# A graph layer on one core: a load buffer more, scratch buffers merged, and a new order of loads

**Profiler page.** The page is one execution under the profiler, slowest core; times in us unless marked ns, Lnnn a source line. Parts: engine busy times, 40 slices in busy tenths (PEclk is TensorE's granted clock), DMA queues, the critical chain, the costliest instruction groups (busy, mean ns, idle before and its releaser), DMA issues.

```text
span 966.1 us, 15614 instructions
## 1 busy us (share of the span) xinstructions
PE 879.2 (91%) x6236; PEld 815.0 (84%) x6236; DVE 552.0 (57%) x579; ACT 560.0 (58%) x982; POOL 114.6 (12%) x157
## 2 busy tenths in 40 slices
PE   0277898799799999999899999999999999999997
PEld 0177898799799999999899989989988888888885
DVE  5261161131151516325442589789988888888885
ACT  2835406426325373562667676483478877877885
POOL 5010101001000011201222113211000000000000
PEclk9999899999999999999999999999999999999999
DMA  9999999999999999999999997989899999999931
GB/s 344 416 421 421 403 421 420 419 419 419 418 410 410 421 419 422 422 421 420 419 417 421 404 390 267 423 342 357 337 377 400 398 391 389 390 386 391 374 147 44
DMA packets 53368, 370.25 MB, mean 383 GB/s; under 512 B 6048, under 2 KB 6176, under 8 KB 9264
## 3 DMA queue, kind: packets, MB, share of 16 engines
q1 hardware_dynamic: 51984, 364.99, 93.3%
q0 software_dynamic: 1312, 4.26, 1.3%
HBM read 365.04 MB, written 4.19 MB: 382 GB/s over the span
## 4 chain that ended last, share of the span: by engine, by line
PE 82%; DMA 13%; issue 2%; SPq 1%; ACT 1%; DVE 0%; POOL 0%; ACTq 0%; DVEq 0%
PE main_ps L888 45%; PE main_ps L917 11%; PE main_ps L925 11%; PE main_ps L919 11%; DMA block_sb<-adj 7%; DMA block_sb<-rows_adj 6%; PE z_ps L867 1%; PE main_ps L898 1%; PE turn_ps L934 1%; DMA guest_sb<-adj 1%; PE z_ps L861 1%; ACT block_sb L996 0%; SPq L717 0%; SPq L714 0%; DVE total_sb L765 0%
## 5 line engine op out<-in xcount | busy, mean ns | idle before, releaser
L888 PE MATMUL main_ps<-z_sb,block_sb 128*128 128x129 f32 x3360 | 391.2, 277 | 24.5 <-DMA block_sb<-adj 20.9
L888 PEld LDWEIGHTS main_ps<-z_sb,block_sb 128*128 128x128 f32 x3360 | 383.7, 193 | 28.3 <-DMA block_sb<-adj 23.7
L996 ACT ACTIVATE block_sb<-block_sb 128x2048 f32<-128x2048 f32 (+3 forms) x93 | 141.3, 1520 | 170.6 <-DMA block_sb<-rows_adj 170.6
L795 DVE TENSOR_TENSOR low_sb<-block_sb,high_sb 128x1024 fp32r<-128x1024 f32 x174 | 207.1, 1236 | 22.3 <-ACT high_sb L1028 21.6
L1028 ACT ACTIVATE high_sb<-block_sb 128x1024 fp32r<-128x1024 f32 x174 | 173.9, 1050 | 64.2 <-issue 36.0
L765 DVE TENSOR_TENSOR total_sb<-total_sb,main_ps 128x516 f32<-128x516 f32 (+1 forms) x98 | 67.5, 689 | 227.9 <-PE main_ps L888 227.8
L917 PE MATMUL main_ps<-high_sb,zhi_sb 128*128 128x512 f32 x472 | 186.9, 396 | 0.0
L919 PE MATMUL main_ps<-high_sb,zlo_sb 128*128 128x512 f32 x472 | 184.2, 390 | 0.0
L888 PE MATMUL main_ps<-z_sb,guest_sb 128*128 128x129 f32 x1056 | 129.0, 282 | 17.4 <-issue 11.0
L888 PEld LDWEIGHTS main_ps<-z_sb,guest_sb 128*128 128x128 f32 x1056 | 125.9, 198 | 18.8 <-issue 12.3
L925 PE MATMUL main_ps<-low_sb,zhi_sb 128*128 128x512 f32 x472 | 126.8, 390 | 0.0
(11 more groups left out here) (54 smaller groups left out, 459.8 us busy)
## 6 DMA issues: line engine op xcount, KB each, us to landing
block_sb<-adj SPq DMA_DIRECT2D x192, 1024.0 KB, 8.6
block_sb<-rows_adj SPq DMA_DIRECT2D x72, 1024.0 KB, 10.2
guest_sb<-adj SPq DMA_DIRECT2D x64, 1024.0 KB, 8.1
guest_sb<-rows_adj SPq DMA_DIRECT2D x16, 1024.0 KB, 8.8
x_sb<-x SPq DMA_DIRECT2D x16, 256.0 KB, 9.9
out<-y_sb POOLq DMA_DIRECT2D x16, 256.0 KB, 6.5
wT_sb<-wT SPq DMA_DIRECT2D x1, 64.0 KB, 2.6
bias_sb<-b POOLq DMA_DIRECT2D x1, 64.0 KB, 6.9
```

Source lines behind the costliest of these rows:

```text
L795: nc.vector.tensor_tensor(low_sb[slot_of[n]][:, 2 * h:2 * h + 2], slot_ap(slot_of[n])[:, 2 * h:2 * h + 2], high_sb[(2 * k + h) % HALVES][: ...
L888: mm = nc.tensor.matmul(stat_tile(pair, c), tile[:, a, c * P:(c + 1) * P], z_sb[:, j, a], start=first and a == 0 and c % 2 == 0, stop=a == ...
L996: nc.scalar.activation(piece, piece, ACT.Copy, accum_out=pieces_sb[:, s, a, which:which + 1]).then_inc(pieces_done, 1)
```

**Starting point.**

| | before |
|---|---|
| median of 3 runs | 969.62 us (968.88 to 970.72) |
| profiled execution | 968.51 us, span 966.1 us |
| busy: TensorE, VectorE, ScalarE, GpSimd | 879.2, 552.0, 560.0, 114.6 us |
| chain that ended last | TensorE 82%, DMA 13%, issue 2% |
| moved by DMA | 370.25 MB, mean 383 GB/s |
| granted clock of TensorE | 0.991 |

**Computes.**

```python
h = jnp.maximum(_layernorm(x, axis=-1), 0.0)
A_hat = adj + jnp.eye(8192)
d_inv_sqrt = A_hat.sum(axis=1) ** (-0.5)
A_norm = d_inv_sqrt[:, None] * A_hat * d_inv_sqrt[None, :]
out = x + A_norm @ h @ W.T + b
```

**Patch.** The normalized rows, their transpose and the taken products share one buffer (`hand_sb`), the fold of the row sums is written over half of its input, and several small tiles keep two strips rather than sixteen. The room makes an 18th slot. Eleven slots take loads throughout; the last seven hold loads up to the strips in `TAIL_ENDS` and then four high parts and the parts of z for columns 6 to 15. One more guest slot lies over the totals of strips 12 to 15, which are zeroed after it has been used (strip 1); blocks of these four strips are not taken ahead before that. Bands, blocks taken ahead, and the blocks that are split products are chosen anew. Products of kept blocks leave out the column of ones. The diff, cut to its core (the rest renames, waits on the new signals, and passes the same rules to the plan):

```diff
@@ -12,40 +12,41 @@
 EPS = 1e-5
 X_AT = 8
 HALVES = 4
-STAGES = HALVES // 2
 BANKS = 4
 SETS = 2
-BANDS = [6, 4, 3, 1, 3, 2, 3, 1, 3, 1, 1, 2, 1, 1, 0, 0]
-
-AHEAD = [0, 13, 31, 26, 31, 3, 5, 6, 1, 2, 4, 3, 0, 0, 0, 0]
-
-LOWER_DIGITS = [0, 0, 0, 0, 0, 0, 2, 0, 0, 4, 4, 1, 0, 4, 4, 8]
-
-KEPT_DIGITS_FROM = 10
-
-DIGITS_FROM = 4
-DIRECT_FROM = 13
-
-
-ONE_SET_FROM = 8
-LONG_FROM = 7
-KEPT_FIRST, AHEAD_FIRST, MIX = True, False, 0.8
+BANDS = [6, 5, 3, 2, 2, 3, 1, 5, 0, 0, 1, 0, 1, 0, 0, 0]
+
+AHEAD = [0, 13, 30, 36, 17, 7, 5, 1, 0, 0, 2, 4, 3, 0, 0, 0]
+
+LOWER_DIGITS = [0, 0, 0, 0, 0, 0, 0, 0, 1, 0, 0, 0, 0, 3, 5, 6]
+
+KEPT_DIGITS_FROM = 11
+
+DIGITS_FROM = 6
+DIRECT_FROM = 12
+
+
+ONE_SET_FROM = 10
+LONG_FROM = 6
+KEPT_FIRST, AHEAD_FIRST, MIX = True, False, 0.9
+
 ALWAYS = 99
-STAGE_END = 6
-DIGIT_ENDS = [14, 12, 10, 8, 6, 4]
-DIGIT_PAIRS = [14, 12, 10, 8, 6, 4]
-SLOTS = 17
-STAGE_AT = SLOTS - STAGES - len(DIGIT_ENDS)
-SLOT_ENDS = [ALWAYS] * STAGE_AT + [STAGE_END] * STAGES + DIGIT_ENDS
+TAIL_ENDS = [10, 11, 9, 6, 6, 10, 11]
+SLOTS = 18
+TAIL_AT = SLOTS - len(TAIL_ENDS)
+SLOT_ENDS = [ALWAYS] * TAIL_AT + TAIL_ENDS
 GUESTS = [(12, 11), (8, 7), (4, 3)]
 LATE_GUESTS = [0, 4, 8, 12]
+
+
+TOTALS_FROM, TOTALS_END = 12, 1
...
-        for i in range(s + 1, n):
+        for i in range(s + 1, n if s > TOTALS_END else TOTALS_FROM):
             columns = [j for j in range(s) if (i, j) not in taken][:left]
             if columns:
                 ahead[s].append((i, columns))
...
-            add("ACT", ("ln3", s), 2.0, (s - 1, 5), ("scale", s), *([("tz", s - 1)] if s else []))
+            add("ACT", ("ln3", s), 2.0, (s - 1, 5), ("scale", s), *([("zsc", s - 1)] if s else []))
...
-            add("DVE", ("fold", s), 0.8, (s, 0), *[("sum", k) for k in self.summed[s]],
-                *([("rows", s - 1)] if s else []))
+            add("DVE", ("fold", s), 0.8, (s, 0), *[("sum", k) for k in self.summed[s]])
...
-            add("DVE", ("own", s), 0.78, (s, 0), ("rows", s), *before[-1:])
+            add("DVE", ("own", s), 0.78, (s, 0), ("rows", s), ("zero", s // 4), *before[-1:])
...
+        for k in range(n // 4):
+            add("POOL", ("zero", k), 2.0, (0, 0) if k < 3 else (TOTALS_END, 0), ("scale", 0))
...
-                self.add("DVE", ("sum", k), 2.6 + (0.7 if i == j else 0), (i, 3), ("load", k))
+                self.add("DVE", ("sum", k), 2.6 + (0.7 if i == j else 0), (i, 3), ("load", k),
+                         *([("rows", i - 1)] if i else []))
...
+    def digit_half(self, j):
+
+        return HALVES + self.n - 1 - j
...
+        total_at = -(-nc.sbuf_base // 32) * 32
         total_sb = sb("total_sb", [P, NS, TILES, WIDE])
         acc_at = -(-nc.sbuf_base // 32) * 32
         acc_sb = sb("acc_sb", [P, 2 * STRIP])
-        fold_sb = sb("fold_sb", [P, STRIP])
         x_sb = sb("x_sb", [P, 2, TILES, D])
-        h_sb = sb("h_sb", [P, TILES, D])
-        carry_sb = sb("carry_sb", [P, STRIP])
+        hand_sb = sb("hand_sb", [P, STRIP])
...
-        pieces_sb = sb("pieces_sb", [P, NS, TILES, 4])
-        rest_sb = sb("rest_sb", [P, NS, TILES])
+        pieces_sb = sb("pieces_sb", [P, 2, TILES, 4])
+        rest_sb = sb("rest_sb", [P, 2, TILES])
         rows_sb = sb("rows_sb", [P, NS, TILES])
         dinv_sb = sb("dinv_sb", [P, NS, TILES])
-        root_sb = sb("root_sb", [P, NS, TILES])
+        root_sb = sb("root_sb", [P, 2, TILES])
...
-        slot_places += [z_at + first * strip_bytes for first in [g[0] for g in GUESTS] + LATE_GUESTS]
+        slot_places += [z_at + first * strip_bytes for first in [g[0] for g in GUESTS]]
+        slot_places += [total_at + TOTALS_FROM * strip_bytes]
+        slot_places += [z_at + first * strip_bytes for first in LATE_GUESTS]
...
-        high_sb = [nc.alloc_sbuf_tensor_at(f"high{k}_sb", [P, 2, STRIP], F32R,
-                                           offset=block_at + STAGE_AT * slot_bytes + k * (slot_bytes // 2))
+        tail_places = [block_at + TAIL_AT * slot_bytes + k * (slot_bytes // 2) for k in range(2 * len(TAIL_ENDS))]
+        high_sb = [nc.alloc_sbuf_tensor_at(f"high{k}_sb", [P, 2, STRIP], F32R, offset=tail_places[k])
                    for k in range(HALVES)]
...
                 if n == sum_order[s][0]:
                     if s > 0:
-                        dve.wait_ge(folded, s)
+                        dve.wait_ge(rows_summed, s)
                     nc.vector.tensor_tensor(acc_sb[:], halves[:, 0], halves[:, 1], ALU.add).then_inc(sums_done, 1)
                 else:
...
             def fold(s):
                 dve.wait_ge(sums_done, sum_place[sum_order[s][-1]])
-                if s >= 1:
-                    dve.wait_ge(rows_summed, s)
-                nc.vector.tensor_tensor(fold_sb[:], acc_sb[:, 0:STRIP], acc_sb[:, STRIP:2 * STRIP],
+                nc.vector.tensor_tensor(acc_sb[:, 0:STRIP], acc_sb[:, 0:STRIP], acc_sb[:, STRIP:2 * STRIP],
                                         ALU.add).then_inc(folded, 1)
...
-                    mm = nc.tensor.transpose(z_ps[:, a], h_sb[:, a], ident_sb[:])
+                    mm = nc.tensor.transpose(z_ps[:, a], hand_sb[:, a * D:(a + 1) * D], ident_sb[:])
...
+                width = D if n in early_of and early[early_of[n]][3] else WIDE
                 for a in range(TILES):
                     for c in range(TILES):
-                        mm = nc.tensor.matmul(stat_tile(pair, c), tile[:, a, c * P:(c + 1) * P], z_sb[:, j, a],
-                                              start=first and a == 0 and c % 2 == 0, stop=a == TILES - 1,
+                        mm = nc.tensor.matmul(stat_tile(pair, c, width), tile[:, a, c * P:(c + 1) * P],
+                                              z_sb[:, j, a, 0:width], start=first and a == 0 and c % 2 == 0, stop=a == TILES - 1,
...
-                    mm = nc.tensor.matmul(stat_tile(0, c, 1, D), fold_sb[:, c * P:(c + 1) * P], ones_sb[:, 0:1],
+                    mm = nc.tensor.matmul(stat_tile(0, c, 1, D), acc_sb[:, c * P:(c + 1) * P], ones_sb[:, 0:1],
...
-                if s >= 1:
-                    act.wait_ge(h_turned, s)
+                wait_hand_used(act, "zraw", s)
                 for a in range(TILES):
-                    nc.scalar.activation(h_sb[:, a], x_sb[:, s % 2, a], ACT.Relu,
+                    nc.scalar.activation(hand_sb[:, a * D:(a + 1) * D], x_sb[:, s % 2, a], ACT.Relu,
                                          bias=shift_sb[:, s % 2, a:a + 1],
                                          scale=rstd_sb[:, s % 2, a:a + 1]).then_inc(h_ready, 1)
             def copy_h(s):
                 act.wait_ge(h_turned, s + 1)
-                wait_carry_used(act, "zraw", s)
-                nc.scalar.activation(carry_sb[:], z_ps[:].rearrange("p a d -> p (a d)"), ACT.Copy).then_inc(hT_ready, 1)
+                nc.scalar.activation(hand_sb[:], z_ps[:].rearrange("p a d -> p (a d)"), ACT.Copy).then_inc(hT_ready, 1)
...
-                wait_carry_used(act, "turn", g)
-                nc.scalar.activation(carry_sb[:], main_ps[:, bank_of[g]], ACT.Copy).then_inc(products_taken, 1)
+                wait_hand_used(act, "turn", g)
+                nc.scalar.activation(hand_sb[:], main_ps[:, bank_of[g]], ACT.Copy).then_inc(products_taken, 1)
...
-                if s == 0:
-                    for k in range(NS // 4):
-                        nc.gpsimd.memset(total_sb[:, 4 * k:4 * k + 4], 0.0).then_inc(totals_zeroed, 1)
+
+            def zero_totals(k):
+                if k == TOTALS_FROM // 4:
+                    wait_slot_left(pool, SLOTS + len(GUESTS))
+                nc.gpsimd.memset(total_sb[:, 4 * k:4 * k + 4], 0.0).then_inc(totals_zeroed, 1)
...
+                nc.gpsimd.tensor_tensor(root_sb[:, s % 2], row_total(s), dinv_sb[:, s], ALU.mult).then_inc(root_ready, 1)
+                if s in clear_place:
+                    pool.wait_ge(rest_ready, nsum_place[s])
+                    nc.gpsimd.memset(pieces_sb[:, s % 2], 0.0).then_inc(pieces_zeroed, 1)
```

More of the change, by code:

```diff
@@ L177, in sort @@
         self.assign_banks()
-        assert len(self.finals) == n and self.digit_columns[0] >= DIGITS_FROM - 1
+        assert len(self.finals) == n and self.digit_columns[0] >= DIGITS_FROM
+        assert HALVES + n - DIGITS_FROM <= 2 * len(TAIL_ENDS)
     def assign_banks(self):
@@ L235, in list_strips @@
             if s in self.digit_columns:
-                late = [("rows", n - 1)] if s < DIGITS_FROM else []
-                add("ACT", ("zhi", s), 0.62, (s, 0), ("zsc", s), *late)
+                add("ACT", ("zhi", s), 0.62, (s, 0), ("zsc", s))
                 add("DVE", ("zlo", s), 0.75, (s, 0), ("zhi", s))
+        for k in range(n // 4):
+            add("POOL", ("zero", k), 2.0, (0, 0) if k < 3 else (TOTALS_END, 0), ("scale", 0))
     def list_early(self):
@@ L248, in list_early @@
                 previous = k
-            self.add("DVE", ("early", q), 0.78, (s, 0.5), ("stat", ks[-1]), *([("own", i)] if kept else []))
```

(82 more changed lines are left out.)

8 lines of the change are left out of this document (2 added, 6 removed).

**Predicted.** TensorE sets the end, with DMA saturated from 50 to 600 us and TensorE never idle from 600 to 920 us. 13 us of idle time filled, less 5 for dearer blocks, is about 8 us shorter: 962 us, range 950 to 976.

**Effect.** Change in run time: -0.36%.

| | before | after |
|---|---|---|
| median of 17 runs each | 969.12 us (966.52 to 973.56) | 965.69 us (964.64 to 969.10) |
| ratio, 95% interval | | 0.9964 [0.9954, 0.9974] |
| profiled execution, span | 968.51, 966.1 us | 966.45, 964.7 us |
| TensorE busy | 879.2 us | 880.6 us |
| moved by DMA | 370.25 MB | 373.39 MB |

The kernel became 3.4 us (0.36%) faster: the forecast way, but less than half of the 8 us forecast.

A forecast was written before the change was run, and what follows sets the result against it.

The forecast's parts named there:

- the 34.5 us that were to be filled: TensorE's idle time from 50 to 600 us, mostly ended by a block landing, in short pieces, the longest 4.2 us.
- how much idle time the added blocks could fill: While DMA is saturated, four more product blocks, 15 us, reach TensorE, of at most 34.5 us idle; 13 us taken.
- the forecast's own count: Row-sum loads by strip: the first eight strips take 65 where they took 69; 91 in all where there were 88.
- the whole stretch from 50 to 600 us as 100% busy: First of two regimes: DMA engines always busy from 50 to 600 us, TensorE busy 515.5 of 550 us.
- the four dearer blocks: Four split products become plain ones on TensorE, 4 x 1.2, about 5 us more work.
- The 2.6 us of the forecast: TensorE time of a split product's 12 matmuls, from 220 us for 1001 instructions.
- The adverse mechanism: Shared buffer and in-place fold chain ScalarE and VectorE to TensorE, slots free later, idle time stays: 975 us; slower 0.25.
- its unbroken work from 600 to 920 us: Second of two regimes: TensorE never idles from 600 to 920 us and sets the pace, not DMA.
- 91 row loads: Row-sum loads by the new bands, where there were 88; the three more come at the end.
- 142 plain and 114 split products: Block counts by the new tables, instead of 138 plain and 118 split.

**Why the prediction was right in its direction and wrong in its size.**

The kernel became 3.4 us faster (969.12 to 965.69 us) and 8 us had been forecast. TensorE sets the end. Most of the forecast gain stayed out because 28.8 of the 34.5 us that were to be filled lay before 350 us, where loads already ran without a break, while the added work came after, where 5.7 us were idle. In the mean of two profiles of each kernel it idles 3.5 us less from 50 to 600 us, executes 1.3 us more, and the outputs end 1.1 us sooner behind the last matmul. The parts that came in both pairs of profiles: TensorE's wait for VectorE to add finished products to the totals fell from 4.5 to 0.9 us, the end became 1.1 us shorter, and 1.9 us of waiting for VectorE's fold of the row sums and about 2 us more of waiting for blocks after 350 us came against it. Waits for blocks before 350 us fell by 2.3 us in one pair and 5.0 in the other. Why the wait for the totals shrank was not tried; one change in the diff that could do it is `ONE_SET_FROM`, by which the plain products of strips 8 and 9 now alternate between two sets of results.

The new order of loads gains only together with the added buffer: with 17 buffers instead of 18 the same kernel took 977.56 us, and with the new tables in the old buffers 991.86 us, both slower than before. The added buffer with the old order was not run.

*The step that failed: how much idle time the added blocks could fill.* The forecast took all 34.5 us of idle time from 50 to 600 us as one pool of waits for blocks, reckoned that four more product blocks (15 us) reach TensorE in it, and booked 13 us. The blocks came: 136 plain matmuls more (32 to a block), over four blocks, between 350 and 600 us. But there only 5.7 us were idle, 4.5 of them in waits for VectorE's sums and not for loads. So the blocks took the time of split products (those with z and block cut into a high and a low part, 12 matmuls each): 20 low-part matmuls fewer, four to a product, are five split products fewer. Four of these are the ones that were exchanged for plain products, and about one moved behind 600 us, while about one plain block came forward from there. What was left for TensorE from 600 us on hardly shrank: 358.8 and 358.6 us in the first pair of profiles, 361.1 and 356.8 us in the second. That the z of the last strip was ready 14 us earlier (692.4 instead of 706.3 us) gave nothing by itself, as from 600 to 920 us TensorE has no idle time in either kernel. From 50 to 350 us, where 28.8 us were idle, TensorE got less than one block more. By strip, the forecast's own count says so: over the first four strips 38 row-sum loads instead of 40; most of the difference comes later.

*Why most of the early idle time stays.* From 50 to 350 us the DMA engines are busy all the time, at 417 and 416 GB/s before and after; a buffer more lets other loads come first, but no byte comes sooner. With half of the bytes taken out of the row loads of strips 1 to 3, and order and buffers kept, the idle time from 50 to 350 us fell from 28.6 to 15.4 us and the time to 945.27 us; ScalarE's sums of these rows were halved with them. Only behind 350 us did the buffer bring bytes sooner: the forecast read the whole stretch from 50 to 600 us as 100% busy, but in the kernel before DMA is busy for 85% of the last 50 us of it (328 GB/s), where the kernel after moves 418 GB/s. About four blocks more land there, where little idle time was left. The Trainium skill ("DMA: Bandwidth & Descriptors", section "Where 436 GB/s comes from") gives 435 GB/s as the ceiling of the ports into SBUF; the measured 417 GB/s lies close below it, and the trace agrees in that no stretch of ten us from 50 to 350 us of the kernel before or after exceeds 425 GB/s. For transfers between HBM and SBUF the same section of the Trainium skill takes the HBM side, about 358 GB/s, to be what binds; these loads ran above that, and the measurement decides.

*A term that was too large: the four dearer blocks.* Each exchange of a split for a plain product was priced at 1.2 us (3.8 less 2.6), about 5 us in all. TensorE's busy time rose by 1.3 us. The 3.8 us are the busy time of the plain matmuls by block, and the busy times of such groups overlap: those of the kernel before add up to 1075 us, while TensorE was busy for 879.2. (Matmuls at half clock are in that mean as well, but in the run with half of the bytes, where the clock stayed up, it is still 3.7 us.) Where TensorE works without a break at full clock, 92 plain matmuls take 10 us, so 32 take 3.5 us; and the low parts of two split products in a row start 2.7 us apart (both from the kernel before):

```profile
200.00:210.00 10.00, 10.00 (x92) 10.00 (x91) 6.88 (x8) 2.00 (x2) 0.00 (x0) 1.00 1.02 421
```

```profile
942.52 1.07 PE L925 MATMUL main_ps<-low_sb,zhi_sb 128*128 128x512 f32 x4
945.24 1.07 PE L925 MATMUL main_ps<-low_sb,zhi_sb 128*128 128x512 f32 x4
```

So the exchange costs about 0.8 us, 3 us for four. The 2.6 us of the forecast came from a row that holds transposes as well. Against the 3 us stand the narrower products (36 blocks, one column of 129, 1.0 us; with the width restored the kernel took 966.76 us, 1.1 us more, within the noise) and two groups fewer to transpose (84 to 76 transposes, 12.6 to 11.4 us). Neither was in the sum.

*A term that was missing: the end.* From the last matmul to the end of the span it is 5.4 us instead of 6.5, in both pairs of profiles. The last matmuls and the last two stores, before and after:

```profile
958.87 0.66 PE L934 MATMUL turn_ps<-ident_sb,carry_sb 128*128 128x128 f32 x4 [0.69 <-ACT carry_sb L1034]
957.74 0.54 POOL L1137 DMA_DIRECT2D out<-y_sb  x1 [2.75 <-ACT y_sb L1040]
961.86 0.54 POOL L1137 DMA_DIRECT2D out<-y_sb  x1 [3.58 <-ACT y_sb L1040]
```

```profile
958.59 0.66 PE L946 MATMUL turn_ps<-ident_sb,hand_sb 128*128 128x128 f32 x4 [0.69 <-ACT hand_sb L1046]
954.58 0.54 POOL L1157 DMA_DIRECT2D out<-y_sb  x1 [11.18 <-ACT y_sb L1052]
961.59 0.54 POOL L1157 DMA_DIRECT2D out<-y_sb  x1 [6.47 <-ACT y_sb L1052]
```

The last store is issued 2.3 us after the last matmul as before, and the span ends 3.1 instead of 4.2 us behind that issue. The store ahead of it was issued 7.0 us earlier instead of 4.1, so the two may meet less; that this is the reason was not tried.

*The adverse mechanism that came small.* The forecast's way to a slower kernel was that one shared buffer for normalized rows, transpose and taken products, and the fold in place, chain the engines to TensorE. After the change the wait for the shared buffer is 7.5 us, once, in the first strip (7.4 us before), and the wait for the fold 32.1 us instead of 30.2, of which 30.2 is again the first strip. The 1.9 us that are new stand in both profiles of the kernel after and in the run with 17 buffers, and not in the run with the new tables in the old, separate buffers. So merging seems to cost TensorE these 2 us and not the whole gain.

*What held:* TensorE as the engine that sets the end, its unbroken work from 600 to 920 us, 91 row loads, 142 plain and 114 split products, and the direction.

**What to carry to other kernels.**

Before idle time is counted as room for work, cut it by stretch and by what ended it, and ask whether the added work is there at that time: here 28.8 of 34.5 us lay before 350 us, the work came after, and the waits there were mostly for VectorE. When the DMA engines are busy without a break, buffers change the order of bytes and not their rate; a run with fewer bytes in the same order shows what the wait is worth. An order of loads that was chosen for a number of buffers should be timed together with it: without the last buffer, or in the old buffers, the new order was 8 to 22 us slower than the old kernel.

**What the runs showed of the hardware that was not expected.**

A gap can cost more than itself. This is the kernel after around a wait of 3.6 us for a block (a line of the timeline, then stretches):

```profile
254.70 5.48 PE L900 MATMUL main_ps<-z_sb,guest_sb 128*128 128x129 f32 x32 [3.61 <-DMA guest_sb<-adj]
```

```profile
256.00:258.00 2.00, 2.00 (x11) 2.00 (x11) 0.00 (x0) 0.83 (x1) 0.00 (x0) 0.50 1.02 426
258.00:260.00 2.00, 2.00 (x18) 2.00 (x18) 0.00 (x0) 1.17 (x2) 0.00 (x0) 0.92 1.01 422
260.00:262.00 2.00, 2.00 (x20) 2.00 (x19) 1.10 (x4) 0.00 (x0) 0.47 (x1) 1.00 1.03 430
```

After the gap TensorE works at a granted clock of 0.50, its level of 1.2 GHz, and executes 11 matmuls in 2 us; at 1.00, 2.4 GHz, it executes 20. The block behind the gap takes 5.48 us. Not each gap of this size has this effect, and what decides was not tried; in the kernel before, a block behind a gap of 3.16 us runs at full clock and takes 3.84 us:

```profile
165.33 3.84 PE L888 MATMUL main_ps<-z_sb,block_sb 128*128 128x129 f32 x32 [3.16 <-DMA block_sb<-adj]
```

The Trainium skill ("TensorE: Matmul & The Clock Gate", section "Part 1: The HAM clock gate") says that the array's clock is at half rate when TensorE has been idle and goes back to full when it is busy; this stretch of the trace agrees, with 0.50 and 1.00. Such stretches count as busy time. In the run with half of the bytes in 29 row loads, where half of the early gaps went away and the clock stayed at full up to the last product, the busy time of the same products was 8.0 us shorter, beside the 13.2 us of gaps.
